# A graph network kernel: one step moved at the start, weights loaded earlier, fewer semaphore clears, and another order in the last group

### What does this kernel compute?

```python
Q, K, V = x @ Wq, x @ Wk, x @ Wv                       # 8 heads of 32, attention among the heads of one node
x1 = softmax(Q K^T / sqrt(32)) @ V                     # per node
agg = segment_sum(x1[dst] * x1[src], dst)              # over edges
h = layernorm(x + agg @ O_w + O_b); h = layernorm(h + relu(h @ f1 + b) @ f2 + b)
x = layernorm(x + GRU(h, h))
g = x @ W;  s = g @ a[:256];  t = g @ a[256:]
e = exp(-leaky_relu(s[src] + t[dst]))
x = layernorm(x + relu(segment_sum(e * g[dst], src) / segment_sum(e, src)))
```

### What was edited?

- `first_lines` moves from VectorE's step 1 to step 2, `spans` from step 2 to 3, `next_lines` on TensorE from step 3 to 4, and `first_gather` on GpSimd from step 1 to step 3.
- Stages clear their semaphores by ranges of neighbouring numbers. The stage of counting, update and weighing is the last and clears none.
- `final_rows` and its stage go. Its work stands in the `Else` branches of the last stage.
- `prefetch["weights"]` is called ahead of counting's steps.
- On TensorE the last stage's loop has two rounds of two groups; groups 5 and 6 are written out behind it. In the last group the last four tiles are taken row block by row block, and VectorE inverts in four parts: rows 0, 1 to 2, 3 to 5, and 6.

```diff
@@ Kit.stage
+            if last:
+                return
-                    for sem in kit.sems:
-                        pool.sem_clear(sem)
+                    numbers = sorted(sem.num for sem in kit.sems)
+                    first = numbers[0]
+                    for n, following in zip(numbers, numbers[1:] + [None]):
+                        if following != n + 1:
+                            pool.sem_clear(range(first, n + 1))
+                            first = following
@@ attention_rows, tensor
                     if isinstance(T, int) and T == 3:
                         lines["count_lines"](pe)
+                    if isinstance(T, int) and T == 4:
                         lines["next_lines"](pe)
@@ attention_rows, gpsimd
-                    if isinstance(T, int) and T == 1:
+                    if isinstance(T, int) and T == 3:
                         lines["first_gather"](pool)
@@ attention_rows, vector
-                    if isinstance(T, int) and T == 1:
+                    if isinstance(T, int) and T == 2:
                         lines["first_lines"](dve)
-                    if isinstance(T, int) and T == 2:
+                    if isinstance(T, int) and T == 3:
                         lines["spans"](dve)
@@ count_and_sum, sync
+                prefetch["weights"](sp)
                 steps(sp, step)
-                sp.wait_ge(ends_ready, TILES)
-                prefetch["weights"](sp)
                 sp.wait_ge(kept, BATCHES * TILES)
@@ weigh_and_sum
+        LAST_TOGETHER = TILES - 4
+        LAST_PARTS = ((0, 1), (1, 3), (3, 6), (6, GROUP))
...
+                def invert_last(part, r0, r1):
+
+                    dve.wait_ge(kept, (GROUPS - 1) * GROUP + r1)
+                    nc.vector.tensor_scalar(rd[:, r0:r1], y[:, r0:r1, D], TINY, None, ALU.max).then_inc(inverted, 1)
+                    dve.wait_ge(inverted, 2 * (GROUPS - 1) + 2 * part + 1)
+                    nc.vector.reciprocal(rd[:, r0:r1], rd[:, r0:r1]).then_inc(inverted, 1)
...
-                invert(GROUPS - 1)
-                for r in range(GROUP):
-                    add_and_stats(GROUPS - 1, r)
-                    if r >= 1:
-                        normalise(GROUPS - 1, r - 1)
+                for part, (r0, r1) in enumerate(LAST_PARTS):
+                    invert_last(part, r0, r1)
+                    for r in range(r0, r1):
+                        add_and_stats(GROUPS - 1, r, part)
+                        if r >= 1:
+                            normalise(GROUPS - 1, r - 1)
                 normalise(GROUPS - 1, GROUP - 1)
@@ weigh_and_sum, tensor
-                def body(J):
-                    for t in range(TOGETHER):
+                def body(J, together=TOGETHER):
+                    for t in range(together):
...
-                group_steps(pe, body)
+                body(0)
+                with pe.Fori(0, (GROUPS - 3) // 2) as i:
+                    for k in range(2):
+                        body(2 * i + 1 + k)
+                body(GROUPS - 2)
+                body(GROUPS - 1, LAST_TOGETHER)
```

More of the change, by code:

```diff
@@ L90, in stage @@
     @contextmanager
-    def stage(self):
+    def stage(self, last=False):
         with ExitStack() as ctx:
@@ L1697, in weigh_and_sum @@
         spread, s_ready, exp_t = (kit.sem("d_" + s) for s in ("s_spread", "s_ready", "exp_t"))
+        sums_in = kit.sem("d_sums_loaded")
         one_set, high_ready, low_ready = (kit.sem("d_" + s) for s in ("one_set", "rows_high", "rows_low"))
@@ L1888, in vector @@
                 edge_walk_vector(nc, dve, walk)
+                with dve.Fori(0, GROUPS) as J:
+                    dve.wait_ge(sums_in, 16 * J + 16)
+                    nc.vector.tensor_scalar(y[:, :, 0:D], y[:, :, 0:D], 0.0, None, ALU.max).then_inc(kept, 1)
+                    nc.vector.tensor_scalar(rd[:], y[:, :, D], TINY, None, ALU.max).then_inc(inverted, 1)
+                    dve.wait_ge(inverted, 2 * J + 1)
+                    nc.vector.reciprocal(rd[:], rd[:]).then_inc(inverted, 1)
+                    dve.wait_ge(kept, J + 1)
+                    for r in range(GROUP):
+                        add_and_stats(J, r)
+                    for r in range(GROUP):
+                        normalise(J, r)
         def keep_spread(act, q):
@@ L1951, in gpsimd, with rstds @@
             flag = pool.value_load(c["flag"][0:1, 0:1], min_val=0, max_val=1)
-            with pool.If(flag == 0):
+            def rstds():
                 with pool.Fori(0, GROUPS) as J:
@@ L1957, in gpsimd @@
                         nc.gpsimd.tensor_tensor(rs[:, r:r + 1], ve[:, r:r + 1], c["half"][:], ALU.pow).then_inc(rstd_ready, 1)
+            with pool.If(flag == 0):
+                rstds()
             with pool.Else():
                 edge_walk_pool(nc, pool, walk, table, sums)
+                rstds()
         def spread_sources(pe, q):
@@ L1981, in products @@
                     return nc.tensor.matmul(acc[:, r, 0:HT], b, high[:, t, :], start=False, stop=(t == TILES - 1))
-                def body(J):
-                    for t in range(TOGETHER):
-                        if isinstance(J, int) and late_spread(t):
+                def body(J, together=TOGETHER):
+                    for t in range(together):
+                        if isinstance(J, int) and J == 0 and late_spread(t):
                             spread_sources(pe, late_spread(t))
@@ L1990, in body @@
                         for r in range(GROUP):
-                            if t == 0 and not isinstance(J, int):
+                            if t == 0 and (not isinstance(J, int) or J >= 1):
                                 pe.wait_ge(kept, J * GROUP + r + 1 - GROUP)
@@ L1999, in body @@
                     for r in range(GROUP):
-                        for t in range(TOGETHER, TILES):
+                        for t in range(together, TILES):
                             last = products(t, r)
@@ L2049, in build @@
             parts = kept_parts[0]
-            with kit.stage() as k:
+            with kit.stage(last=True) as k:
                 over, st_kept, flagged = k.sem("counting_over"), k.sem("s_and_t_kept"), k.sem("d_flag_set")
@@ L2089, in _ @@
                         weighing["vector"](dve)
-        with kit.stage() as k:
-            final_rows(nc, k, c, xmid, sums, out)
 def _pad(a, n, fill):
```

115 lines of the change are left out of this document (28 added, 87 removed).

### What did one profiled run look like?

One profiled execution on the slowest core, in us unless ns is written; L12 is line 12 of the kernel. 1 busy time (PEld: TensorE's weight loads), 2 busy tenths in 40 slices (PEclk: granted clock), 3 DMA queues, 4 the chain that ended last, 5 costly groups with the idle time before them and its releaser, 6 DMA issues.

```text
span 2470.2 us, 47573 instructions
## 1 busy us (share of the span) xinstructions
PE 2379.3 (96%) x16121; PEld 1989.7 (81%) x16121; DVE 1925.1 (78%) x3246; ACT 1286.1 (52%) x2174; POOL 582.7 (24%) x679
## 2 busy tenths in 40 slices
PE   7999979999999999979999999999999999999995
PEld 5777668777777787756666666899999999999995
DVE  7999966666666666457777676799989898989895
ACT  2333368888888888634544444554343334333432
POOL 4999910000000100044334342000100010101010
PEclk9999989999999999989999999899999999999998
DMA  2111123333333333341241210556555555554552
GB/s 77 47 47 47 33 97 121 121 134 136 121 122 122 144 128 121 136 153 35 67 131 61 75 46 31 121 122 119 115 100 119 94 108 105 113 99 102 113 103 51
DMA packets 416753, 243.15 MB, mean 98 GB/s; under 512 B 333872, under 2 KB 408368, under 8 KB 410320
## 3 DMA queue, kind: packets, MB, share of 16 engines
q1 hardware_dynamic: 408336, 231.40, 34.2%
q10 hardware_dynamic: 7056, 6.43, 0.7%
q0 software_dynamic: 1200, 3.28, 0.5%
HBM read 48.25 MB, written 112.48 MB: 65 GB/s over the span
## 4 chain that ended last, share of the span: by engine, by line
PE 48%; issue 34%; POOL 2%; SPq 1%; DMA 1%; ACT 1%; DVE 0%; POOLq 0%; ACTq 0%; DVEq 0%
PE b_pagg L1609 23%; PE u_hf L657 10%; PE u_mo L641 7%; PE b_pcounts L1620 6%; POOL d_rstd L1957 2%; PE u_tp L630 2%; PE u_tp L701 0%; DMA agg<-b_sums 0%; DMA u_agg<-agg 0%; ACT b_counts L1648 0%; SPq L589 0%; ACT b_counts L1649 0%; SPq L582 0%; SPq L152 0%; SPq L163 0%
## 5 line engine op out<-in xcount | busy, mean ns | idle before, releaser
L1979 PE MATMUL d_acc<-d_rows_high,d_weights_high 128*128 128x258 f32 x2401 | 681.1, 284 | 6.3 <-issue 4.2
L1980 PE MATMUL d_acc<-d_rows_low,d_weights_high 128*128 128x258 f32 x2401 | 679.8, 283 | 0.0
L1981 PE MATMUL d_acc<-d_rows_high,d_weights_low 128*128 128x258 f32 x2401 | 679.3, 283 | 0.0
L1609 PE MATMUL b_pagg<-x_parts,b_counts 128*128 128x512 f32 x2401 | 608.2, 403 | 0.0
L1928 ACT CAST d_weights_high<-d_weights 128x896 fp32r<-128x896 f32 x343 | 323.5, 944 | 486.4 <-PE d_acc L1981 291.0
L1609 PEld LDWEIGHTS b_pagg<-x_parts,b_counts 128*128 128x128 f32 x2401 | 438.1, 189 | 91.6
L1979 PEld LDWEIGHTS d_acc<-d_rows_high,d_weights_high 128*128 128x128 f32 x2401 | 456.1, 190 | 7.0 <-issue 7.0
L1980 PEld LDWEIGHTS d_acc<-d_rows_low,d_weights_high 128*128 128x128 f32 x2401 | 456.2, 190 | 0.0
L1981 PEld LDWEIGHTS d_acc<-d_rows_high,d_weights_low 128*128 128x128 f32 x2401 | 456.2, 190 | 0.0
L1851 DVE TENSOR_TENSOR d_weights_low<-d_weights,d_weights_high 128x896 fp32r<-128x896 f32 x343 | 372.9, 1087 | 51.2 <-ACT d_weights_high L1928 49.9
L1843 DVE SCALAR_TENSOR_TENSOR d_weights<-d_s_exp,d_t_cap,d_counts 128x896 f32<-128x896 f16 (+1 forms) x343 | 392.8, 1146 | 8.6 <-issue 6.2
(11 more groups left out here) (169 smaller groups left out, 2779.6 us busy)
## 6 DMA issues: line engine op xcount, KB each, us to landing
edge_counts<-b_counts SPq DMA_DIRECT2D x49, 1568.0 KB, 5.2
node_table<-u_table SPq DMA_DIRECT2D x7, 903.0 KB, 4.7
qx<-in_x SPq DMA_DIRECT2D x49, 128.0 KB, 2.0
x_table<-x_tile ACTq DMA_DIRECT2D x49, 128.0 KB, 1.7
agg<-b_sums SPq DMA_DIRECT2D x49, 128.0 KB, 4.1
u_x<-x_table SPq DMA_DIRECT2D x7, 896.0 KB, 5.2
u_agg<-agg SPq DMA_DIRECT2D x7, 896.0 KB, 7.3
u_nodes<-in_x SPq DMA_DIRECT2D x7, 896.0 KB, 5.2
```

Of the source, the lines that this page charges most:

```text
L1609: last = nc.tensor.matmul(pagg[:, o, :], ca[:, o, hi, :], x1_parts[:, hi].rearrange("p m d -> p (m d)"), start=(hi == 0), stop=(hi == TILE ...
L1979: nc.tensor.matmul(acc[:, r, 0:HT], a, high[:, t, :], start=(t == 0), stop=False)
L1980: nc.tensor.matmul(acc[:, r, 0:HT], a, low[:, t, :], start=False, stop=False)
L1981: return nc.tensor.matmul(acc[:, r, 0:HT], b, high[:, t, :], start=False, stop=(t == TILES - 1))
```

### What were the times without the change?

| | |
|---|---|
| median of 3 runs | 2470.21 us |
| the profiled execution | 2471.91 us, span 2470.2 us |
| TensorE busy | 2379.3 us, 96% of the span, 16121 matmuls |
| VectorE, ScalarE, GpSimd busy | 78%, 52%, 24% |
| mean granted TensorE clock | 0.981 of full speed |
| attention, counting, update, last stage | about 0 to 313, 317 to 1050, 1050 to 1560, 1560 to 2470 us |

### What happened to the run time?

New time over old: 0.9868, so faster.

| | median us | runs | lowest to highest |
|---|---|---|---|
| kernel before | 2470.1 | 4 | 2466.9 to 2471.9 |
| changed kernel | 2436.9 | 4 | 2435.6 to 2440.9 |
| changed kernel, a second series | 2434.2 | 4 | 2433.3 to 2437.7 |

The ratio to the kernel before is 0.9868, 95% interval 0.9856 to 0.9881; in the second series 0.9868 again (0.9853 to 0.9882; before 2467.6 there). The profiled execution took 2435.6 us, its span is 2433.8. The difference of medians is 33.3 us, the sum of the prediction was 31.7, and 2436.9 lies 2.6 us under the predicted 2439.5, inside its range.

A forecast was written before the change was run, and what follows sets the result against it. TensorE was taken to bound the kernel, so only stretches where it waits or has nothing left pay. Terms 4.4 + 3.1 + 12.3 + 7.0 - 0.5 + 3.8 + 1.6 = 31.7 gave 2439.5 us, range 2431 to 2452.

The forecast's parts named there:

- First lines, 4.4: Attention's start: tile 0 goes ahead of `e_line`, so TensorE's sums come earlier; gain 4.4 us, bounds 3.0 to 4.9.
- The 2.3 us: Attention's start: part of the 4.4 lost if the shared-port rule makes the gather last through a VectorE instruction beside it.
- Clears, 3.1 and 12.3: Between attention and counting, 50 single clears become one, gain 3.1 us; at the end clears and general-finish block go, 12.3.
- Handover, 7.0: Counting to update: x1 and agg issued earlier without weights ahead, VectorE starts sooner; gain 7.0 us, bounds 2.3 to 8.5.
- the shift holds: Update: the second group's rows also land 6 to 8 us earlier, so the handover's gain is kept.
- Gather beside the weights, -0.5: Counting's start: the `e_pair` gather may land late beside the weights; loss 0.5 us taken, out of 0 to 3.
- Branch, 3.8: Last stage: one fewer backward branch of TensorE's loop; gain 3.8 us, 2.2 idle and 1.6 clock, bounds 0 to 4.0.
- Rival 1: Last stage: leaving TensorE's loop costs as much, or VectorE's own backward branch takes its place; 2443.3 us, chance 0.11.
- Last group, 1.6: Last group by four: TensorE stalls 2.1 us, clock charged 1.6, last normalisation starts earlier; gain 1.6 us, bounds -1 to 3.2.
- Rival 2: Loads limited by landing: rows land late at update (gain 2.3, not 7.0), counting's gather pays 3; 2446.7 us, chance 0.10.
- Rival 3: Attention: GpSimd and VectorE collide in every tile, 1.19 us each over 46 tiles; slower, 2494 us, chance 0.03.
- Rival 4: Part doesn't act: TensorE's straight code fetched too slowly, or something unseen takes over the end's work; 2452 us, chance 0.06.

The follow-up runs named there:

- the clears alone: Kernel before, with only each stage's semaphores cleared in ranges, the general finish's block and its clears kept: 2455.9 us, ratio 0.9958.
- The experiment with the rows first: Changed kernel, with the second group's x1 and agg loaded ahead of the rest of the weights in update: 2433.9 us, ratio 0.9857.

### Why was the prediction right, step by step?

- *First lines, 4.4:* 4.9 in the table, of which 4.1 are the edit's. The shift carried by TensorE is 4.1, 0.3 under the estimate, mainly because the two sums came 6.94 us apart and not 6.7; attention's last tiles give the rest (below). The gather took 1.19 us, from 33.45 on; VectorE's product beside it ran from 33.79 to 36.08, and ended 1.4 us after the gather. The 2.3 us were not lost, and the Trainium skill (SBUF — State Buffer, "SBUF: two separate sides") does not say that they would be: it has VectorE hold the shared port pair in a two-port mode, or with two inputs in SBUF, and of this product's two inputs one, `p_qk`, is in PSUM; whether it ran in a two-port mode no view shows. I had applied the rule to any VectorE instruction.
  Where attention's last microseconds differ, a window of before, and one of after from the same product on (columns as in rows 4, the last three being PEclk, DMA share and GB/s):

```profile
306.00:309.00 3.00, 2.92 (x7) 2.38 (x8) 2.96 (x3) 0.00 (x0) 0.03 (x1) 0.50 0.08 22
```

```profile
301.90:304.90 3.00, 2.90 (x13) 2.39 (x13) 2.97 (x3) 0.07 (x1) 0.04 (x1) 1.00 0.21 66
```

  TensorE is at the lower clock in the one and not in the other: 1.5 us. The kernel with the clears alone, whose attention is that of before, kept its clock there (`e_verdict` at 310.6, not 312.1), so no edit made them; half of them are in the table's mean.

- *Clears, 3.1 and 12.3:* 2.9 and 11.3. The range clear costs 0.31 us and not 0.1 (0.05 to 0.50 for the five of the clears alone). At the end the sum let the program stop where the first clear stood, 2.5 us behind the start of the last normalisation; it stops 3.5 us behind it. The last store's landing (up to 2.3 us instead of 1.7) is a part of that one microsecond, the rest stays open.
- *Handover, 7.0:* 8.0 in the means. The one shift I had is two: 5.8 up to the first `u_h` (VectorE starts 6.4 us earlier behind its last sum, 6.95 between the two traces shown, and loses 0.6 while its multiplications run beside GpSimd, 5.02 instead of 2.44 us), and 2.2 in update, of which the second group's rows are 1.4; there "the shift holds" was too little. Its reason was not right either: seven loads of the rest of the weights still stand ahead of the second group's rows in SyncE's queue (from 1044.46 to 1049.65), and VectorE still waits 5.55 us for that agg (6.92 before), which I had named as a sign of being wrong. The experiment with the rows first shows what they cost.
- *Gather beside the weights, -0.5:* mis-sized. VectorE waited 1.4 to 2.2 us in seven profiles, and counting grew by 1.5. I had taken 0.5 out of 0 to 3. The gather's landing went from 2.9 to 5.7 us; the packet rule of the Trainium skill (DMA: Bandwidth & Descriptors, "Queues, rings and completion order"), from which I had worked out 2 us lost and 1 seen, came nearer to the 2.8 lost and 1.5 seen; that the engines alternate by packets is shown by no run here.
- *Branch, 3.8:* 3.2 for this step from two to one; 3.2 to 3.8 by the counts of 0, 1, 2 and 4 branches. The 2.2 idle us came each time (2.0 to 2.4), the 1.6 of the clock did not: they should have been a chance here too. Rival 1 is wrong: the round that became straight code has no gap.
- *Last group, 1.6:* 1.4 or 3.0, 1.8 in the mean. The stall is 2.30 us (2.1 foretold). The charge of 1.6 us for the clock was right in five profiles of seven, and wrong in the one shown; it should have been a chance, not a term.
- Rival 2's half came true (the gather), its other half (rows landing late) didn't. Rival 3's collision did not occur: TensorE was busy 247.54 of 253.00 us in attention, 98% where it was 99%. Rival 4 is wrong too: the straight code has no gap, and 11.3 of the 12.3 us at the end came.

That the total was within 3 us is partly luck: measured less foretold the terms are off by +0.5, -0.2, -1.0, +1.0, -1.0, -0.6 and +0.2, and that cancels to -1.1. The first of these is itself the clock's 0.8 less the edit's 0.3.

### What carries over to other kernels?

When edits are worth 1 to 5 us and runs differ by as much, cut every profile at the same marks and compare the stages over all profiles that share the code; two traces of the same code differed by up to 4.5 us in update. Where a load is moved into an idle queue, ask what small transfer starts beside it: its landing can double (2.9 to 5.7 us here), and starting the load one step later cost nothing. And an early wait on a producer that follows the consumer (the last low weights) has a best place: one tile later the stall was gone, and the rows still came soon enough.

### What did the runs show of the chip?

A backward branch of TensorE's loop left it idle for 2.0 to 2.4 us and, where the granted clock fell behind it, cost 1.6 us more; 3.2 to 3.8 us in the means. Its record shows 3.9 to 4.3 us where it goes back, and 74 ns where it doesn't. A clear of one semaphore takes 63 ns from the next in a row of them, one clear of the range of 50 took 0.31 us. After an identical idle time of 2.30 us TensorE's granted clock fell in five of seven profiles and stayed in two; behind the loop's branch it fell after 1.97 us idle and stayed after 2.12 us in one and the same profile. In the changed kernel the DMA moved 350 to 400 GB/s from 1047 to 1054 us, while update's weights and rows were loaded, and the order of those loads was worth 6 us of update in its one profile.
